# The expert loop of a sparse transformer layer, taken in pairs of slots

## The diff under test

A step of the loop now takes two slots. Every operation of ScalarE and VectorE covers two slots, and so do TensorE's waits and signals; the matmuls and transposes per slot stay as they were, as do GpSimd's scatter and SyncE's load of one slot each. A step is the transposes of pair p+1, the up projections of pair p, the transposes of pair p-1 and the down projections of pair p-2. The ring keeps its 12 buffers. PSUM banks and work tiles are laid out anew for pairs, the down projection goes to one bank instead of two by turns, and TensorE waits for the low part of pair p before it transposes pair p+1. TensorE's copy of the expert number out of its register is kept from the up projection for the down projection.

```diff
+EHELD = 8
+NP = (NS + 1) // 2
+UP_BANK = (0, 2)
+X_BANK, AT_BANK, DN_BANK = (2, 5), (7, 4), 6
...
-        rxh = sb("rxh", [P, 2, P], F32R)
-        rxl = sb("rxl", [P, 2, P], F32R)
+        rxh = sb("rxh", [P, 4, P], F32R)
+        rxl = sb("rxl", [P, 4, P], F32R)
         sc = sb("sc", [P, NT * H])
         sd = sb("sd", [P, C, 2 * H])
-        pr = sb("pr", [P, C, 2 * H])
+        pr = sc[:].rearrange("p (c r) -> p c r", c=C)
...
-        sg = prod_w[:, 2 * P:2 * P + 2 * F].rearrange("p (b w) -> p b w", b=2)
-        ra = prod_w[:, 2 * P + 2 * F:2 * P + 4 * F].rearrange("p (b w) -> p b w", b=2)
-        Wk = fw[:, UN * ROW:UN * ROW + (UN + 4) * P]
+        sg = prod_w[:, 2 * P:2 * P + 4 * F].rearrange("p (b w) -> p b w", b=4)
+        Wk = fw[:, UN * ROW:UN * ROW + (UN + 8) * P]
         yb = Wk[:, 0:UN * P].rearrange("p (u e) -> p u e", e=P)
-        raT = Wk[0:FH + 1, UN * P:(UN + 4) * P].rearrange("p (b w) -> p b w", b=2)
+        raT = Wk[0:FH + 1, UN * P:(UN + 8) * P].rearrange("p (b w) -> p b w", b=2)
+        A_AT = UN * ROW + (UN + 8) * P
+        ra = fw[:, A_AT:A_AT + 4 * F].rearrange("p (b w) -> p b w", b=4)
...
-            for j in range(-1, NS + 4):
-                if j in between:
-                    between[j]()
-                run(j)
-
-        def has(j):
-            return 0 <= j < NS
+            for p in range(-1, NP + 2):
+                if p in between:
+                    between[p]()
+                run(p)
...
-                if has(j - 3):
-                    v = (j - 3) % UN
-                    pool.wait_ge(r_y, j - 2)
+            for p in range(NP):
+                pool.wait_ge(r_y, p + 1)
+                for j in range(2 * p, 2 * p + width(p)):
...
-            def run(j):
-                if has(j + 1):
-                    b = (j + 1) % 2
-
-                    dve.wait_ge(r_xh, j + 2)
-                    dve.tensor_tensor(rxl[:, b, :], PS[:, b, 0:P], rxh[:, b, :].bitcast(F32), ALU.subtract).then_inc(r_xl, 1)
-                if has(j):
-                    b = j % 2
-                    dve.wait_ge(r_sg, j + 1)
-                    dve.tensor_tensor(ra[:, b, :], sg[:, b, :], PS[:, 2 + b, F:F2], ALU.mult).then_inc(r_a, 1)
-                if has(j - 2):
-                    b, v = j % 2, (j - 2) % UN
-                    dve.wait_ge(r_dn, j - 1)
-                    dve.tensor_scalar(yb[:, v, :], PS[:, 6 + b, 0:P], RX[:, v, CWT:CWT + 1], None, ALU.mult).then_inc(r_y, 1)
+            def run(p):
+                if has(p + 1):
+                    q, w = 2 * ((p + 1) % 2), width(p + 1)
+                    dve.wait_ge(r_xh, p + 2)
+                    dve.tensor_tensor(rxl[:, q:q + w, :].rearrange("p b e -> p (b e)"), x_bank(p + 1),
+                                      rxh[:, q:q + w, :].rearrange("p b e -> p (b e)").bitcast(F32), ALU.subtract).then_inc(r_xl, 1)
+                if has(p):
+                    q, w = 2 * (p % 2), width(p)
+                    dve.wait_ge(r_sg, p + 1)
+                    dve.tensor_tensor(ra[:, q:q + w, :], sg[:, q:q + w, :], ups(p, F, F2), ALU.mult).then_inc(r_a, 1)
+                if has(p - 2):
+                    w, v = width(p - 2), 2 * (p - 2) % UN
+                    dve.wait_ge(r_dn, p - 1)
+                    dve.tensor_tensor(yb[:, v:v + w, :], PS[:, DN_BANK, 0:w * P].rearrange("p (b e) -> p b e", e=P),
+                                      RX[:, v:v + w, CWT:CWT + 1].to_broadcast([P, w, P]), ALU.mult).then_inc(r_y, 1)
...
-            def run(j):
-                if has(j + 1):
-                    b = (j + 1) % 2
-                    act.wait_ge(r_tp, j + 2)
-                    act.activation(rxh[:, b, :], PS[:, b, 0:P], ACT.Copy).then_inc(r_xh, 1)
-                if has(j):
-                    b = j % 2
-                    act.wait_ge(r_up, j + 1)
-                    act.activation(sg[:, b, :], PS[:, 2 + b, 0:F], ACT.Silu).then_inc(r_sg, 1)
-                if has(j - 1):
-                    b = (j - 1) % 2
-                    act.wait_ge(r_at, j)
-                    act.activation(raT[0:FH, b, :], PS[0:FH, 5 - b, 0:2 * P], ACT.Copy).then_inc(r_att, 1)
+            def run(p):
+                if has(p + 1):
+                    q, w = 2 * ((p + 1) % 2), width(p + 1)
+                    act.wait_ge(r_tp, p + 2)
+                    act.activation(rxh[:, q:q + w, :].rearrange("p b e -> p (b e)"), x_bank(p + 1),
+                                   ACT.Copy).then_inc(r_xh, 1)
+                if has(p):
+                    q, w = 2 * (p % 2), width(p)
+                    act.wait_ge(r_up, p + 1)
+                    act.activation(sg[:, q:q + w, :], ups(p, 0, F), ACT.Silu).then_inc(r_sg, 1)
+                if has(p - 1):
+                    b, w = (p - 1) % 2, width(p - 1)
+                    act.wait_ge(r_at, p)
+                    act.activation(raT[0:FH, b, 0:2 * w * P], PS[0:FH, AT_BANK[b], 0:2 * w * P], ACT.Copy).then_inc(r_att, 1)
...
-            held = [pe.alloc_register(f"expert{v}") for v in range(HELD)]
-
-            def read_expert(j, u):
-
-                at = slice(j, j + 1) if isinstance(j, int) else bass.ds(j, 1)
-                pe.reg_load(held[u % HELD], emi[0:1, at])
-
-            def expert(u):
-                return pe.snap(held[u % HELD], min_val=0, max_val=NE - 1)
-
-
-
-
-            def run(j):
-                if has(j + 1):
-                    b, v = (j + 1) % 2, (j + 1) % UN
-                    if j == 0:
+            held = [pe.alloc_register(f"expert{v}") for v in range(EHELD)]
+
+            def read_expert(j):
+
+                pe.reg_load(held[j % EHELD], emi[0:1, j:j + 1])
+
+            value = {}
+
+            def expert(j):
+
+                value[j] = pe.snap(held[j % EHELD], min_val=0, max_val=NE - 1)
+                return value[j]
+
+            def run(p):
+                if has(p + 1):
+                    if has(p):
+                        pe.wait_ge(r_xl, p + 1)
+                    if p == 0:
+                        pe.wait_ge(s_wl, NW)
+                    for i in range(width(p + 1)):
+                        j = 2 * (p + 1) + i
+                        pe.wait_ge(d_rx[j % UN], 16 * (j // UN + 1))
+                        ins = pe.transpose(x_bank(p + 1)[:, i * P:(i + 1) * P], RX[:, j % UN, 1:P + 1], ident)
+                    ins.then_inc(r_tp, 1)
+                if has(p):
+                    q = 2 * (p % 2)
+                    if p == 0:
                         pe.wait_ge(s_sm, NG * NB)
-                    pe.wait_ge(d_rx[v], 16 * ((j + 1) // UN + 1))
-                    pe.transpose(PS[:, b, 0:P], RX[:, v, 1:P + 1], ident).then_inc(r_tp, 1)
-                if has(j):
-                    b = j % 2
-                    e = expert(j)
-                    if j == 0:
-                        pe.wait_ge(s_wl, NW)
                         pe.wait_ge(d_bup, 32)
                         pe.wait_ge(l_w2, 16)
-                    pe.wait_ge(r_xl, j + 1)
-                    for k, (x, w) in enumerate(((rxh, w13h), (rxl, w13h), (rxh, w13l))):
-                        ins = pe.matmul(PS[:, 2 + b, 0:F2], x[:, b, :], w[:, bass.ds(e * F2, F2)], start=(k == 0), stop=(k == 2))
+                    if not has(p + 1):
+                        pe.wait_ge(r_xl, p + 1)
+                    for i in range(width(p)):
+                        e = expert(2 * p + i)
+                        for k, (x, w) in enumerate(((rxh, w13h), (rxl, w13h), (rxh, w13l))):
+                            ins = pe.matmul(PS[:, UP_BANK[p % 2] + i, 0:F2], x[:, q + i, :], w[:, bass.ds(e * F2, F2)],
+                                            start=(k == 0), stop=(k == 2))
                     ins.then_inc(r_up, 1)
-                    if has(j + 1):
-                        read_expert(j + 1, j + 1)
-                if has(j - 1):
-                    b = (j - 1) % 2
-                    pe.wait_ge(r_a, j)
-                    if j == 2:
+                    if has(p + 1):
+                        for i in range(width(p + 1)):
+                            read_expert(2 * (p + 1) + i)
+                if has(p - 1):
+                    q, b = 2 * ((p - 1) % 2), (p - 1) % 2
+                    pe.wait_ge(r_a, p)
+                    if p == 1:
+                        pe.wait_ge(s_ax, NG)
+                    if p == 2:
                         pe.wait_ge(s_za, NG)
-                    pe.transpose(PS[0:FH, 5 - b, 0:P], ra[:, b, 0:FH], ident)
-                    pe.transpose(PS[0:FH, 5 - b, P:2 * P], ra[:, b, FH:F], ident).then_inc(r_at, 1)
-                if has(j - 2):
-                    b = j % 2
-                    e = expert(j - 2)
-                    if j == 2:
-                        pe.wait_ge(s_ax, NG)
-                    pe.wait_ge(r_att, j - 1)
-                    if not has(j - 1):
-                        pe.wait_ge(r_y, j - 3)
-                    for k in range(2):
-                        n = FH + 1 - k
```

(105 more changed lines are left out.)

## The program it belongs to

```python
xf = xn.reshape(-1, 128)                        # 4096 tokens
scores = softmax(xf @ gate_w + gate_b)
top_vals, top_idx = top_k(scores, 2)
cw = (one_hot(top_idx, 16) * top_vals[..., None]).sum(axis=1)
h = einsum('td,edh->teh', xf, w1) + b1          # w1: 16 x 128 x 176
g = einsum('td,edh->teh', xf, w3) + b3
a = silu(h) * g
y = einsum('teh,ehd,te->td', a, w2, cw) + cw @ b2
z = silu(xf @ sw1 + sb1) * (xf @ sw3 + sb3) @ sw2 + sb2
out = x + attn + y + z
```

## Baseline

| what | value |
|---|---|
| time, median of 3 runs | 278.54 us (277.15 to 278.65) |
| profiled execution: its own time / its span | 272.63 us / 270.8 us |
| busy in the span: TensorE, VectorE, ScalarE, GpSimd | 226.2, 172.8, 114.6, 152.8 us |
| stretch 150 to 200 us: the same four engines | 41.74, 26.81, 24.92, 28.32 us of 50, granted clock 1.00 |
| slots begun from 150.5 to 247.7 us | 59, one in 1.68 us on average |
| chain of waits, share of the span | TensorE 58%, VectorE 21%, unknown queue 9%, issue 6%, ScalarE 3% |

### Its profile

One profiled execution on the slowest core, in us unless ns is written; L12 is line 12 of the kernel. 1 busy time (PEld: TensorE's weight loads), 2 busy tenths in 40 slices (PEclk: granted clock), 3 DMA queues, 4 the chain that ended last, 5 costly groups with the idle time before them and its releaser, 6 DMA issues.

```text
span 270.8 us, 4954 instructions
## 1 busy us (share of the span) xinstructions
PE 226.2 (84%) x1311; PEld 173.3 (64%) x1311; DVE 172.8 (64%) x507; ACT 114.6 (42%) x337; POOL 152.8 (56%) x171
## 2 busy tenths in 40 slices
PE   8989993999979959985986888978878788888782
PEld 6655671954757527455875777767766777677660
DVE  5999835758857757991644555455454556575666
ACT  2278953023020721420544555455445455454430
POOL 7236575576666766770254655645564556555562
PEclk9999979599999997997999999999999999999998
DMA  5999411111336531110022322232232349446566
GB/s 206 355 401 287 118 56 44 46 54 55 115 118 232 150 98 44 67 57 11 10 74 85 91 77 87 79 92 85 73 89 81 85 130 261 159 100 195 184 194 223
DMA packets 27580, 33.61 MB, mean 124 GB/s; under 512 B 4818, under 2 KB 23506, under 8 KB 27202
## 3 DMA queue, kind: packets, MB, share of 16 engines
q1 hardware_dynamic: 22436, 22.89, 28.8%
q0 software_dynamic: 4576, 9.91, 10.4%
q10 hardware_dynamic: 544, 0.52, 0.6%
HBM read 18.97 MB, written 14.33 MB: 123 GB/s over the span
## 4 chain that ended last, share of the span: by engine, by line
PE 58%; DVE 21%; another core or an unknown queue 9%; issue 6%; ACT 3%; DMA 1%; DVEq 0%
PE PS L1176 15%; PE PS L1197 14%; PE PS L1049 5%; PE PS L1166 3%; PE PS L1185 3%; PE PS L1186 3%; PE PS L1016 3%; DVE XR L483 3%; PE PS L1017 3%; DVE fw L779 2%; DVE rxl L771 2%; PE PS L985 2%; PE PS L1026 2%; DVE sS L629 2%
## 5 line engine op out<-in xcount | busy, mean ns | idle before, releaser
L456 POOL DMA_INDIRECT ydram<-fw x79 | 76.5, 968 | 67.7 <-DVE fw L779 43.2
L447 POOL DMA_INDIRECT xslot<-XR,idx x64 | 62.0, 969 | 34.2 <-issue 16.1
L1197 PE MATMUL PS<-fw 89*128 (+1 forms) x316 | 50.4, 281 | 2.1 <-ACT fw L947 1.7
L779 DVE TENSOR_SCALAR fw<-PS,fw 128x128 f32<-128x128 f32 x79 | 27.6, 349 | 33.0 <-PE PS L1197 28.6
L1176 PE MATMUL PS<-w13h,rxh 128*128 x79 | 32.6, 412 | 19.1 <-DVE rxl L771 16.8
L1197 PEld LDWEIGHTS PS<-fw 89*128 89x128 f32 (+1 forms) x316 | 41.3, 190 | 5.7 <-issue 4.8
L939 ACT ACTIVATE rxh<-PS 128x128 fp32r<-128x128 f32 x79 | 22.0, 278 | 45.8 <-PE PS L1166 36.1
L775 DVE TENSOR_TENSOR prod<-prod,PS 128x176 f32<-128x176 f32 x79 | 26.6, 337 | 21.1 <-ACT prod L943 12.7
L1049 PE MATMUL PS<-sw,sS 128*128 128x128 f32 (+1 forms) x192 | 29.9, 326 | 11.4 <-DVE sS L623 4.6
L1049 PEld LDWEIGHTS PS<-sw,sS 128*128 128x128 f32 (+1 forms) x192 | 28.8, 238 | 15.0 <-issue 9.4
L943 ACT ACTIVATE prod<-PS 128x176 f32<-128x176 f32 x79 | 25.0, 316 | 25.0 <-PE PS L1176 15.8
(11 more groups left out here) (148 smaller groups left out, 348.6 us busy)
## 6 DMA issues: line engine op xcount, KB each, us to landing
fw<-xslot SPq DMA_DIRECT2D x79, 72.0 KB
fw<-in_w SPq DMA_DIRECT2D x1, 2816.0 KB, 16.7
X<-in_x SPq DMA_DIRECT2D x8, 256.0 KB, 5.9
XR<-ydram SPq DMA_DIRECT2D x4, 512.0 KB
fw<-in_w SPq DMA_DIRECT2D x1, 1536.0 KB
xnT<-ydram SPq DMA_DIRECT2D x3, 512.0 KB
out<-X SPq DMA_DIRECT2D x5, 256.0 KB
ydram<-fw POOLq DMA_INDIRECT x79
```

Source lines behind the costliest of these rows:

```text
L447: pool.indirect_dma_start(xslot, bass.IndirectOffsetOnAxis(ap=idx[:, k, t:t + 1], axis=0), XR[:, t, :], None).then_inc(d_sc[k][h][q], 16)
L456: pool.indirect_dma_start(ydram, bass.IndirectOffsetOnAxis(ap=RX[:, v, TOK:TOK + 1].bitcast(I32), axis=0), yb[:, v, :], None).then_inc(d_y ...
L779: dve.tensor_scalar(yb[:, v, :], PS[:, 6 + b, 0:P], RX[:, v, CWT:CWT + 1], None, ALU.mult).then_inc(r_y, 1)
L1197: ins = pe.matmul(PS[:, 6 + b, 0:P], raT[0:n, b, k * P:(k + 1) * P], w2[0:n, bass.ds(e * 2 * P + k * P, P)], start=(k == 0), stop=(k == 1))
```

## Expected

The prediction took TensorE to bound the kernel in the loop. From 278.5 us it took off 13 us of bubbles and added 6 us for fetches, fill and drain, giving 271.5 us, range 263 to 283.

## Measured

New time over old: 1.039, so slower.

The changed kernel took 287.02 us (median of 10 runs, 285.22 to 290.97) against 276.24 us for the kernel before in the same comparison (median of 10, 274.14 to 278.65). The ratio is 1.039, with a 95% interval of 1.034 to 1.044: slower by 10.8 us. The profiled execution has a span of 283.9 us, 13.1 more than before. The profiled execution of the kernel before took 272.63 us, less than the fastest of its ten unprofiled runs, so differences between these two profiles come out somewhat too large.

The account below looks back on a forecast made before the run.

Parts of the forecast that it names:

- the bubbles: TensorE's loop: 33 us beyond 99.5 us of work, from late signals; a pair step's slack should return 15 to 20 us.
- the ring closes at 1.5 us a slot: Ring of 12 buffers: longer-held slots limit the loop to 1.5 us a slot, giving back 13 us, not 20.
- three steps S: Ring buffer's hold: S is one pair step, forecast 3.0 us; rows stay three S plus one step's work, 2.5 us.
- 6S = 3S + 9.0: Ring of 12 buffers closing after six steps: 6S = 3S + 2.5 + 6.5, so S = 3.0 us.
- The terms for scatter and load: Ring's round trip: scatter and its landing 2.4 us, second scatter behind the first 1.27, new load 2.2.
- The way to the other side that was named: Ring loads: landing in 4 us, not 2.2, above all behind fetches; 1.8 us a slot, 285 us; slower overall 0.27.
- fetches, fill and drain cost 6 us: Loop's ends: fetches near the end delay loads, and filling and draining a pair pipeline costs more, together about 6 us.
- the register copies are off the path: TensorE's copies of the expert number: those saved are off the path; no gain was entered for them.

## Afterwards

### Why the prediction was wrong

Forecast were 271.5 us and a faster kernel; the kernel took 287.0 us and became slower, by 3.9%, and the time lay above the range of 263 to 283.

**The main cause** is the ring of 12 buffers. Taking two slots at a time keeps a buffer's rows from their transpose to the scatter of the result for 16.3 us instead of 9.0, since the work is spread over four steps and a step is now twice as long. The buffer comes back after 21.5 us, TensorE runs dry and waits 23.1 us for loads where it had waited for none. With 20 buffers instead of 12 the pair loop went from 3.9% above the old kernel to 0.6% above it, and on one chip, with a second PSUM bank for the down projection in both, from 3.2% to 0.6%. The single-slot loop gained nothing from 20 buffers (ratio 1.011, 0.998 to 1.025). The old single-slot loop cut to 8 buffers shows the same stalls and is 1.8% slower (0.7 to 2.9%).

**That the bubbles are waits that more slack would hide, 15 to 20 us of them.** The prediction set 33 us of bubbles beside 99.5 us of TensorE's work. The rows bear this arithmetic out (59 slots at 1.68 us on average, 1.26 undisturbed), but the step built on it gave less than forecast. The wait for the low part did go, from 16.8 to 0.4 us. With 20 buffers, so that the ring was out of the way up to slot 59, the pair loop's waits had moved to the down projection, 18.3 us, and with a second bank to the transposes of the gated part, 12.3 us; all waits of its matmuls came to 33 us against 32 for the single-slot loop with 20 buffers. In time it gained something all the same: on that chip it took 1.72 us a slot over slots 14 to 58, where the single-slot loops with 20 buffers and with the single register copy took 1.84 and 1.87, and it began slot 58 10.5 and 11.8 us before them. The profile of the old kernel in the main comparison also has 1.72 us a slot and began slot 58 only 2.6 us later, but it is of an uncommonly fast execution (272.63 us). These are single profiled executions, so all that can be said is that somewhere between 3 and 12 us came back up to there, and not the forecast's 15 to 20.

**That the ring closes at 1.5 us a slot.** This is the step that failed: the right mechanism, with a term of the sum too small. The hold from transpose to scatter was put at three steps S of 3.0 us + 2.5 + 0.6 = 12.1 us and measured 16.3. Part of that is the ring's own echo. In the prediction's equation 6S = 3S + 9.0 every microsecond that is missing from the fixed terms makes each step a third of a microsecond longer, and three steps are again held. The measured round trip of 21.5 us, less three steps of 3.59 (two slots of 1.79), leaves 10.8 us for the fixed terms instead of 9.0, and 10.8 / 3 is 3.6 us a step, 1.8 a slot, where 3.0 and 1.5 were forecast. Most of what is missing lies inside the hold (means over slots 14 to 47): a pair's down projection ends three steps and 3.3 us after its first transpose, not 2.5, as TensorE also stands within that step; VectorE then waits 0.64 us for its signal, none in 11 of 17 pairs and 1.1 to 2.0 us in the other six, which is TensorE's late signal on the ring's way, counted at nothing; and scaling and the start of the scatter take 1.24 us, not 0.6. The terms for scatter and load were near: 2.8 us from the scatter's start to the next issue (taken as 2.4), 1.5 to the last packet and 1.0 more to the transpose (together taken as 2.2). The way to the other side that was named, the ring asking 1.8 us a slot and a kernel of 285 us, is what happened, but not for its reason: loads did not take 4 us but 1.5 in the steady part, and 1.9 on average, 3.6 at most, for slots 58 to 78.

**That fetches, fill and drain cost 6 us.** They cost more. Slots 58 to 78, with the fetches, took 41.8 us against 34.5, though they hold the ring's waits too; with 20 buffers it was still 39.3 us, against 35.9 for single slots with 20 buffers on the same chip. From the last transpose to the end it was 17.5 us against 13.1, and in the profiles of all four pair loops 17.5 to 19.6 against 12.6 to 14.2 in the four of single slots. This drain is a price of pairs that no ring takes away. Together the two stages cost the pair loop with 20 buffers 3.4 + 5.7 = 9.1 us, about as much as it was ahead at slot 58, and so it ends no faster. The fill cost nothing: the four pair loops began slot 14 at 141.6 to 146.6 us, the four single-slot loops at 147.7 to 150.2.

**That the register copies are off the path.** This held: copying the expert number once, in the old loop alone, gave a ratio of 1.0015 (0.996 to 1.007).

Not settled is what delays TensorE's signals; see below.

### What to carry to other kernels

Before work is taken in larger pieces, count how long each ring buffer is held: a ring of n buffers allows one piece in (hold + scatter + load) / n, and the hold grows with the step times the depth of the pipeline. Here 7.15 us of spare lead shrank to 0.98 when the hold grew by 7.3. Take the terms of the hold from measured rows, with stalls and late signals in them; in a ring that is too short each microsecond left out lengthens every step. A bubble whose cause is unknown should not be entered whole as a gain: here the waits moved through three hand-overs, and between 3 and 12 of the 15 to 20 us came back. Look also at the drain: here it grew from 13.1 to 17.5 us.

### What the runs showed of the hardware

TensorE's signals come late and in batches. The pair loop with 20 buffers and one down bank, timeline:

```profile
189.28 0.38 PE L1200 MATMUL PS<-kc,fw 128*128 128x128 f32 x2
...
192.08 0.42 DVE L808 TENSOR_TENSOR fzb<-PS,fw 128x256 f32<-128x256 f32 x1 [2.92 <-remote]
192.12 0.38 ACT L969 ACTIVATE rxh<-PS 128x256 fp32r<-128x256 f32 x1 [2.94 <-remote]
...
192.78 1.15 PE L1240 MATMUL PS<-fw 89*128 x8 [1.71 <-DVE fzb L808]
```

The transposes end at 189.66 by the rows, and ScalarE, free since 189.18, starts on them at 192.12. The trace's record of signals has those of the down projection, the transposes, the up projection and the second transposes at 192.06, 192.10, 192.18 and 192.24, though the rows put their ends at 189.44, 189.66, 190.63 and 191.06: they come 2.6, 2.4, 1.6 and 1.2 us late. Between such batches many signals come 0.01 to 0.02 us after the reported end. In the kernel before, from 150 to 215 us, the latest came 1.7 us late. TensorE's stalls of this kind are evenly spaced, and by work rather than by time: in the old loop one in about 5.1 us, three slots (166.4, 171.4, 176.5, 181.5, 186.6, 191.7), in this one one in 7.0 us, four slots (163.1, 170.0, 177.0, 184.1, 191.1, 198.1). Either way TensorE needs some 1.7 us for a slot.

Two readings remain. The signals may be held up while the matmuls run as the rows say; or the matmuls take longer than the rows say, and TensorE has little idle time to give back. The Trainium skill, in Perfetto Trace Analysis under "Tensor Engine Instruction (MATMUL, LD_WEIGHTS)", says that the reported end of a matmul is estimated from its size and that the signal leaves only when PSUM has acknowledged the writes. The trace agrees in that signals come after the reported ends, here up to 2.6 us; it also shows that many come within 0.02 us, so the writing by itself is not what delays the batches. A batch of four in 0.18 us, which covers more than 1.5 us of rows, speaks against the second reading taken alone. No run here separates the two.

GpSimd's scatter of one slot took 2.0 us from its start to its last packet, in every kernel alike in the steady part (means of 1.91 to 2.04), and SyncE's load of 72 KB 1.4 to 1.5 us from its issue to its last packet. The Trainium skill, in DMA: Bandwidth & Descriptors under "Anatomy of one DMA — SWDGE (gpsimd) path", puts the fixed part of such a transfer of GpSimd at about 2.0 us, its completion included. The trace is near it: in the kernel before, the signals of the scatters of slots 30 and 31 were complete 2.2 us after their start.
